# Softmax probabilities of two graph layers scaled on ScalarE instead of VectorE, with a new order of jobs

## The diff under test

The job b_p1 (b_p2) is cut in two. VectorE keeps the reciprocal of the row sums, as a job of its own, b_r1 (b_r2). The product goes to ScalarE, as two activations with a scale per partition, one for each graph.

```diff
@@ ScalarE
+                elif kind in ("b_p1", "b_p2"):
+                    k = kind[-1]
+                    gate.wait_ge(*end_of(f"b_r{k}", q))
+                    for g in range(G):
+                        ins = start(act(prob[q][:, g, :], prob[q][:, g, :], ACT.Copy, scale=rtotal[k][q][:, g:g + 1]))
+                    ins.then_inc(done[kind], 1)
@@ VectorE
-                elif kind in ("b_p1", "b_p2"):
+                elif kind in ("b_r1", "b_r2"):
                     k = kind[-1]
                     gate.wait_ge(*end_of(f"b_exp{k}", q))
-                    link(start(eng.reciprocal(rtotal[k][q][:, :], total[k][q][:, :])))
-                    start(eng.tensor_tensor(prob[q][:, :, :], prob[q][:, :, :],
-                                            rtotal[k][q][:, :].unsqueeze(2).broadcast_to([P, G, P]), ALU.mult))\
-                        .then_inc(done[kind], 1)
+                    start(eng.reciprocal(rtotal[k][q][:, :], total[k][q][:, :])).then_inc(done[kind], 1)
```

```diff
-    a_hi.0.1 a_hi.0.0 w0_hi.0.0 a_lo.0.1 p_scale.0.0 w0_lo.0.0 a_lo.0.0 w0_hi.0.1 w0_lo.0.1 a_V.0.0@3 a_vout.0.0
-    w0_hi.0.2 a_V.0.1@0 a_vout.0.1 a_split.0.0 a_hi.1.0 w0_lo.0.2 a_lo.1.0 a_Q.0.1@3 a_Q.0.0@1 a_hi.1.1 a_qout.0.1
-    a_lo.1.1 a_K.0.1@2 a_qout.0.0 a_K.0.0@3 a_rows.0.0@0 a_V.1.0@1 a_hi.2.0 a_hi.2.1 a_lo.2.1 a_lo.2.0 a_kout.0.1
...
+    a_hi.0.1 a_hi.0.0 a_lo.0.0 p_scale.0.0 a_lo.0.1 w0_hi.0.0 w0_lo.0.0 w0_hi.0.1 a_V.0.1@1 s_vec.0.1@3 a_V.0.0@2
+    w0_lo.0.1 s_vecout.0.1 a_Q.0.0@0 a_vout.0.1 w0_hi.0.2 a_vout.0.0 a_hi.1.1 a_hi.1.0 a_Q.0.1@3 w0_lo.0.2 a_K.0.0@1
+    a_qout.0.1 a_kout.0.0 a_lo.1.0 a_lo.1.1 a_K.0.1@2 a_hi.2.1 a_hi.2.0 a_split.0.0 a_lo.2.0 a_kout.0.1 a_V.1.1@3
...
```

More of the change, by code:

```diff
@@ L40 @@
 ORDER = """
-    a_hi.0.1 a_hi.0.0 w0_hi.0.0 a_lo.0.1 p_scale.0.0 w0_lo.0.0 a_lo.0.0 w0_hi.0.1 w0_lo.0.1 a_V.0.0@3 a_vout.0.0
-    w0_hi.0.2 a_V.0.1@0 a_vout.0.1 a_split.0.0 a_hi.1.0 w0_lo.0.2 a_lo.1.0 a_Q.0.1@3 a_Q.0.0@1 a_hi.1.1 a_qout.0.1
-    a_lo.1.1 a_K.0.1@2 a_qout.0.0 a_K.0.0@3 a_rows.0.0@0 a_V.1.0@1 a_hi.2.0 a_hi.2.1 a_lo.2.1 a_lo.2.0 a_kout.0.1
-    a_kout.0.0 a_rowsout.0.0 a_V.1.1@3 a_vout.1.1 a_vout.1.0 a_hi.3.0 A_score.0.0 A_score.0.1 A_max.0.1 a_K.1.1@2
-    s_vec.0.1@1 a_K.1.0@3 a_split.1.0 a_hi.3.1 a_Q.1.1@0 A_max.0.2 s_vecout.0.1 A_exp.0.1 A_turn.0.1@1 A_max.0.3
@@ L46 @@
[L46 to L95, removed]
@@ L96 @@
-    c_stats.3.0 c_centre.3.0 c_zn.3.1 c_guess.3.0 c_zn.3.0 c_gain.2.0""".split()
+    a_hi.0.1 a_hi.0.0 a_lo.0.0 p_scale.0.0 a_lo.0.1 w0_hi.0.0 w0_lo.0.0 w0_hi.0.1 a_V.0.1@1 s_vec.0.1@3 a_V.0.0@2
+    w0_lo.0.1 s_vecout.0.1 a_Q.0.0@0 a_vout.0.1 w0_hi.0.2 a_vout.0.0 a_hi.1.1 a_hi.1.0 a_Q.0.1@3 w0_lo.0.2 a_K.0.0@1
+    a_qout.0.1 a_kout.0.0 a_lo.1.0 a_lo.1.1 a_K.0.1@2 a_hi.2.1 a_hi.2.0 a_split.0.0 a_lo.2.0 a_kout.0.1 a_V.1.1@3
+    a_K.1.1@1 a_rows.0.0@2 a_qout.0.0 a_V.1.0@0 A_score.0.0 a_rowsout.0.0 a_kout.1.1 A_score.0.1 a_hi.3.0 A_max.0.3
@@ new lines @@
+    a_vout.1.1 a_vout.1.0 a_hi.3.1 a_lo.2.1 A_exp.0.3 a_K.1.0@2 a_Q.1.1@1 a_kout.1.0 A_max.0.0 A_max.0.2 a_lo.3.0
+    a_qout.1.1 a_lo.3.1 a_V.2.0@3 a_V.2.1@0 A_turn.0.3@2 A_exp.0.2 A_mul.0.3 a_vout.2.1 a_K.2.1@1 a_split.1.0
+    p_prod.0.0 A_max.0.1 A_exp.0.0 a_bias.3.0 a_bias.0.0 a_kout.2.1 p_prod.0.1 s_qk.0.1@0 a_Q.1.0@2 a_K.2.0@1
+    A_exp.0.1 a_qout.1.0 s_qkout.0.1 p_vec.0.1 a_vout.2.0 a_kout.2.0 a_bias.1.0 A_turn.0.1@2 A_turn.0.2@3 a_rows.1.0@0
+    A_mul.0.2 a_rowsout.1.0 w_hi.0.0 A_turn.0.0@1 A_score.1.0 A_score.1.1 A_mul.0.0 A_mul.0.1 a_V.3.1@0 a_split.2.0
@@ new lines @@
+    A_max.1.0 a_vout.3.1 A_exp.1.0 A_max.1.1 p_vec.0.0 A_max.1.3 A_max.1.2 a_Q.2.1@3 A_sum.0.0@1 w_hi.0.3 a_qout.2.1
+    A_exp.1.2 A_val.0.0@2 A_inv.0.0 a_Q.2.0@3 A_exp.1.1 A_turn.1.0@0 A_div.0.0 A_mul.1.0 a_qout.2.0 A_exp.1.3 w_lo.0.0
+    a_bias.2.0 p_mask.0.0 a_rows.2.0@2 s_qk.0.0@1 A_turn.1.2@3 A_res.0.1 a_rowsout.2.0 b_hi.0.1 A_res.0.0 b_lo.0.1
+    A_turn.1.3@0 b_hi.0.0 s_qkout.0.0 A_score.2.0 A_score.2.1 b_lo.0.0 A_mul.1.2 a_V.3.0@3 A_max.2.1 A_turn.1.1@1
+    A_mul.1.1 p_mask.3.0 a_vout.3.0 a_split.3.0 w_lo.0.3 b_t.0.1@2 w_hi.0.1 b_y.0.1@3 b_t.0.0@1 A_mul.1.3 b_tout.0.1
@@ new lines @@
+    b_yout.0.1 A_sum.1.0@2 A_max.2.0 A_exp.2.1 A_max.2.3 A_max.2.2 A_val.1.0@0 b_tout.0.0 A_exp.2.2 A_exp.2.0
+    A_inv.1.0 b_y.0.0@1 b_yout.0.0 A_turn.2.1@3 A_div.1.0 A_exp.2.3 p_prod.0.2 b_S.0.0@2 A_res.1.0 b_hi.1.0 A_res.1.1
+    a_rows.3.0@0 a_rowsout.3.0 A_mul.2.1 A_turn.2.2@1 b_sout.0.0 b_lo.1.0 A_mul.2.2 A_turn.2.0@3 A_score.3.0
+    A_score.3.1 A_mul.2.0 b_exp1.0.0 A_turn.2.3@2 b_hi.1.1 b_lo.1.1 w_hi.0.4 b_r1.0.0 b_y.1.0@0 w_hi.0.5 b_p1.0.0
+    b_t.1.0@1 b_PT.0.0@3 A_max.3.2 A_max.3.1 A_mul.2.3 A_max.3.0 A_exp.3.2 b_tout.1.0 b_yout.1.0 A_sum.2.0@2
@@ new lines @@
+    b_ptout.0.0 A_max.3.3 b_ctx.0.0@3 w_hi.0.2 A_val.2.0@0 A_inv.2.0 b_stats.0.0 b_y.1.1@2 A_div.2.0 p_mask.2.0
+    A_res.2.0 A_exp.3.0 b_t.1.1@1 A_exp.3.3 b_guess.0.0 A_turn.3.2@0 b_zn.0.0 A_mul.3.2 b_yout.1.1 b_tout.1.1
+    A_turn.3.3@2 b_hi.2.0 A_res.2.1 A_exp.3.1 b_S.1.0@1 A_turn.3.0@3 A_mul.3.3 b_lo.2.0 A_mul.3.0 A_turn.3.1@0
+    A_mul.3.1 b_y.2.0@2 b_hi.2.1 p_mask.1.0 b_sout.1.0 b_xT.0.0@3 b_lo.2.1 b_x2.0.0 A_sum.3.0@0 b_yout.2.0 w_lo.0.1
+    A_inv.3.0 b_exp1.1.0 b_r1.1.0 A_val.3.0@2 A_div.3.0 b_t.2.0@1 s_vec.0.3@3 b_p1.1.0 b_tout.2.0 b_t.2.1@0 A_res.3.0
@@ new lines @@
+    s_vecout.0.3 b_tout.2.1 b_y.2.1@3 b_hi.3.0 A_res.3.1 b_PT.1.0@1 b_ptout.1.0 b_xT.0.1@0 b_x2.0.1 b_S.2.0@2
+    b_yout.2.1 w_lo.0.4 b_hi2.0.0 b_ctx.1.0@0 b_lo.3.0 b_sout.2.0 b_stats.1.0 b_hi.3.1 b_lo.3.1 b_t.3.0@3 p_vec.0.2
+    b_exp1.2.0 b_hi2.0.1 b_lo2.0.0 b_tout.3.0 b_guess.1.0 b_lo2.0.1 b_t.3.1@1 b_y.3.0@2 b_tout.3.1 b_r1.2.0 b_zn.1.0
+    b_yout.3.0 b_y.3.1@3 b_yout.3.1 b_S.3.0@1 b_f.0.1@2 b_p1.2.0 b_f.0.0@3 b_PT.2.0@0 w_lo.0.5 b_fout.0.1 b_sout.3.0
+    b_xT.1.0@2 b_xT.1.1@1 b_fout.0.0 b_kb.0.0@3 b_x2.1.0 b_ptout.2.0 b_kbout.0.0 w_lo.0.2 b_x2.1.1 b_hi2.1.0
@@ new lines @@
+    b_exp1.3.0 b_ctx.2.0@0 b_stats.2.0 b_hi2.1.1 b_r1.3.0 b_exp2.0.0 b_lo2.1.0 b_lo2.1.1 b_r2.0.0 b_guess.2.0
+    b_f.1.0@2 b_p2.0.0 b_fout.1.0 b_zn.2.0 b_f.1.1@1 b_RT.0.0@3 b_rtout.0.0 b_o.0.1@2 b_oout.0.1 b_p1.3.0 b_xT.2.0@0
+    b_PT.3.0@3 b_fout.1.1 b_o.0.0@1 b_ptout.3.0 b_xT.2.1@2 b_x2.2.0 b_hi2.2.0 b_x2.2.1 b_hi2.2.1 b_lo2.2.0 b_kb.1.0@3
+    c_hi.0.1 b_lo2.2.1 b_oout.0.0 c_hi.0.0 b_ctx.3.0@0 b_f.2.0@1 b_kbout.1.0 b_f.2.1@3 c_lo.0.1 b_exp2.1.0 c_lo.0.0
+    c_Q.0.1@2 b_stats.3.0 b_fout.2.0 b_guess.3.0 b_fout.2.1 b_r2.1.0 b_zn.3.0 b_p2.1.0 c_qout.0.1 c_Q.0.0@1 c_K.0.0@3
@@ new lines @@
+    c_qout.0.0 b_RT.1.0@2 c_kout.0.0 b_rtout.1.0 c_K.0.1@1 b_xT.3.1@0 b_kb.2.0@2 b_kbout.2.0 b_xT.3.0@3 c_kout.0.1
+    C_score.0.0 b_x2.3.1 b_x2.3.0 b_hi2.3.1 C_score.0.1 C_max.0.1 b_hi2.3.0 C_max.0.2 b_o.1.1@1 b_o.1.0@0 b_exp2.2.0
+    b_oout.1.0 b_r2.2.0 C_max.0.0 b_oout.1.1 b_lo2.3.1 c_V.0.0@2 C_exp.0.1 c_hi.1.0 b_p2.2.0 b_lo2.3.0 c_hi.1.1
+    c_lo.1.0 c_lo.1.1 b_f.3.1@3 b_fout.3.1 b_f.3.0@0 b_RT.2.0@1 c_K.1.0@3 c_vout.0.0 b_rtout.2.0 b_o.2.0@1 b_fout.3.0
+    b_oout.2.0 C_turn.0.1@0 p_prod.0.3 c_kout.1.0 b_o.2.1@3 c_V.1.0@1 C_exp.0.2 c_hi.2.0 C_max.0.3 C_exp.0.3
@@ new lines @@
+    c_vout.1.0 C_mul.0.1 c_lo.2.0 b_kb.3.0@2 b_oout.2.1 c_hi.2.1 b_kbout.3.0 c_Q.1.1@3 C_turn.0.3@0 p_vec.0.3
+    c_Q.1.0@1 c_qout.1.1 C_exp.0.0 c_qout.1.0 b_exp2.3.0 C_mul.0.3 c_K.1.1@2 C_turn.0.2@3 C_turn.0.0@1 C_mul.0.2
+    b_r2.3.0 C_score.1.0 c_kout.1.1 b_p2.3.0 c_bias.1.0 c_lo.2.1 C_score.1.1 C_mul.0.0 C_max.1.3 c_Q.2.0@3 b_RT.3.0@1
+    b_rtout.3.0 c_K.2.0@0 C_max.1.2 C_max.1.1 c_qout.2.0 C_sum.0.0@1 C_exp.1.3 c_kout.2.0 C_val.0.0@2 c_K.2.1@0
+    C_max.1.0 C_inv.0.0 C_exp.1.1 b_o.3.0@3 b_o.3.1@1 C_div.0.0 b_oout.3.0 c_kout.2.1 C_turn.1.3@0 b_oout.3.1
@@ new lines @@
+    C_mul.1.3 C_exp.1.0 C_exp.1.2 c_Q.2.1@3 c_qout.2.1 c_ohi.0.0 c_ohi.0.1 C_turn.1.0@2 C_turn.1.1@0 C_turn.1.2@1
+    c_hi.3.0 c_hi.3.1 C_mul.1.0 C_score.2.0 C_score.2.1 C_mul.1.1 C_mul.1.2 c_lo.3.0 c_bias.0.0 C_max.2.0 C_max.2.2
+    C_sum.1.0@3 C_exp.2.0 C_val.1.0@2 c_lo.3.1 C_inv.1.0 C_div.1.0 C_max.2.3 C_exp.2.2 c_olo.0.1 c_olo.0.0 c_Q.3.0@0
+    c_O.0.0@1 c_ohi.1.1 c_K.3.0@2 c_qout.3.0 c_ohi.1.0 C_turn.2.0@0 C_exp.2.3 C_max.2.1 c_stats.0.0 C_mul.2.0
+    c_kout.3.0 C_turn.2.2@3 c_K.3.1@2 C_turn.2.3@0 c_guess.0.0 C_exp.2.1 c_olo.1.0 C_mul.2.2 c_kout.3.1 c_Q.3.1@3
@@ new lines @@
+    c_qout.3.1 C_turn.2.1@2 c_zn.0.0 C_mul.2.3 C_mul.2.1 C_score.3.0 C_score.3.1 C_max.3.2 c_V.2.0@0 c_norm.0.0
+    C_max.3.1 C_max.3.3 c_olo.1.1 C_exp.3.2 C_sum.2.0@1 c_vout.2.0 C_max.3.0 C_inv.2.0 C_val.2.0@2 C_exp.3.3
+    C_turn.3.3@0 C_turn.3.2@3 c_O.1.0@1 C_mul.3.3 C_mul.3.2 C_div.2.0 C_exp.3.0 C_exp.3.1 c_stats.1.0 c_ohi.2.0
+    c_guess.1.0 c_ohi.2.1 C_turn.3.1@2 C_turn.3.0@0 c_V.3.0@3 C_mul.3.1 C_mul.3.0 c_gain.0.0 c_zn.1.0 c_olo.2.0
+    c_olo.2.1 c_bias.2.0 C_sum.3.0@2 c_vout.3.0 c_bias.3.0 C_inv.3.0 C_sum.3.1@0 C_inv.3.1 c_O.2.0@3 c_norm.1.0
@@ L99 @@
+    C_val.3.1@0 C_val.3.0@2 c_stats.2.0 c_guess.2.0 C_div.3.1 C_div.3.0 c_ohi.3.1 c_ohi.3.0 c_olo.3.1 c_zn.2.0
```

(2 more changed lines are left out.)

## The program it belongs to

```python
# layer 1 (the second)
q = node_fts @ Wq + bq
k = node_fts @ Wk + bk
scores = jnp.einsum('bod,bid->boi', q, k) / denom
mask = rel_edges == 0
scores = jnp.where(mask, -1e+18, scores)
attn = jax.nn.softmax(scores, axis=2)
attn = jnp.where(mask, 0.0, attn)
ctx = jnp.einsum('boi,bie->boe', attn, node_fts) @ Wc
x = node_fts + ctx
...                                  # layer norm over the features
# layer 2 (the third)
feat_proj = jnp.einsum('bnh,oh->bno', feats, fc_w) + fc_b
q = jnp.einsum('bnh,oh->bno', feat_proj, q_w) + q_b
k = jnp.einsum('bnh,oh->bno', feat_proj, k_w) + k_b
logits = q + jnp.swapaxes(k, 2, 1)
masked = logits + (1.0 - adj_mat) * NEG_INF
masked = jnp.where(masked >= 0, masked, LEAKY_SLOPE * masked)
atten = jax.nn.softmax(masked, axis=-1)
out = jnp.einsum('bnm,bmh->bnh', atten, feat_proj)
return out + feats
```

## Baseline

| | |
|---|---|
| time, median of 3 runs | 144.56 us (144.17 to 144.73) |
| the profiled execution | 144.74 us, its span 142.4 us |
| spans of the 8 cores | 141.1 to 142.4 us |
| TensorE matmuls (PE) | 129.7 us busy, 91% |
| VectorE (DVE) | 110.9 us busy, 78% |
| ScalarE (ACT) | 104.2 us busy, 73% |
| GpSimd (POOL) | 69.9 us busy, 49% |
| chain that ended last | PE 67%, DVE 17%, DMA 5%, issue 4%, ACT 2% |

### Its profile

How to read it: one execution, slowest core, us unless ns; L and a number is a source line. 1 busy time by engine, 2 the same in 40 slices (tenths; PEclk the granted TensorE clock), 3 DMA queues, 4 the chain that set the end, 5 groups by cost and what they waited for, 6 DMA issues and landing times.

```text
span 142.4 us, 3936 instructions; the slowest of 8 cores (141.1 to 142.4 us)
## 1 busy us (share of the span) xinstructions
PE 129.7 (91%) x1468; PEld 115.9 (81%) x1468; DVE 110.9 (78%) x292; ACT 104.2 (73%) x342; POOL 69.9 (49%) x106
## 2 busy tenths in 40 slices
PE   5988999999999999999987999999999999998900
PEld 5887988788889899899776799999979898987600
DVE  4430655898799999979899978783899889989980
ACT  3397897998898966694866889998696955934520
POOL 1036697999669532269270613806106415440670
PEclk9999999999999999999999999999999999999995
DMA  3989989200000000000000000000000000200014
GB/s 96 222 209 302 342 249 284 82 0 5 5 0 5 0 0 5 0 0 2 5 0 2 0 0 5 0 0 5 0 5 0 7 0 0 75 3 2 27 47 147
DMA packets 4050, 7.60 MB, mean 53 GB/s; under 512 B 576, under 2 KB 1856, under 8 KB 3904
## 3 DMA queue, kind: packets, MB, share of 16 engines
q1 hardware_dynamic: 3888, 7.34, 17.3%
q10 hardware_dynamic: 144, 0.02, 0.1%
HBM read 6.31 MB, written 1.05 MB: 52 GB/s over the span
## 4 chain that ended last, share of the span: by engine, by line
PE 67%; DVE 17%; DMA 5%; issue 4%; ACT 2%; SPq 2%; DVEq 0%
PE psum L799 53%; PE psum L802 14%; DMA xT<-xT_in 5%; DVE negmax L616 3%; DVE stats L687 2%; DVE pT L629 2%; SPq L325 2%; DVE half L694 1%; DVE rsquare L702 1%; DVE w0k L663 1%; DVE inverseT L647 1%; DVE mv L690 1%; DVE rstd L706 1%; DVE turned L643 1%; ACT w0k L533 1%
## 5 line engine op out<-in xcount | busy, mean ns | idle before, releaser
L517 ACT ACTIVATE expS<-psum,negmax 128x128 f32<-128x128 f32 x128 | 35.8, 402 | 2.5 <-DVE negmax L616 2.4
L377 POOL TENSOR_TENSOR loT<-xT,hiT 128x256 fp32r<-128x256 f32 x22 | 16.2, 751 | 26.2 <-ACT hiT L468 26.1
L616 DVE TENSOR_REDUCE negmax<-psum 128x4 f32<-128x512 f32 x32 | 20.7, 683 | 8.3 <-PE psum L799 8.3
L629 DVE SCALAR_TENSOR_TENSOR pT<-adjT,psum 128x512 f32<-128x512 f32 x32 | 21.2, 680 | 4.8 <-PE psum L802 4.7
L802 PE MATMUL psum<-ident,expS 128*128 128x128 f32 x128 | 18.3, 274 | 0.0
L802 PEld LDWEIGHTS psum<-ident,expS 128*128 128x128 f32 x128 | 14.6, 140 | 1.2 <-issue 0.2
L468 ACT ACTIVATE hiT<-xT 128x256 fp32r<-128x256 f32 x24 | 9.4, 422 | 3.3 <-DMA xT<-xT_in 3.0
L483 ACT ACTIVATE qT<-psum,columns 128x256 f32<-128x256 f32 (+1 forms) x14 | 7.3, 533 | 3.6 <-PE psum L799 3.5
L799 PE MATMUL psum<-kT,qT 32*128 32x128 f32 x256 | 9.4, 283 | 0.0
L404 POOL TENSOR_TENSOR xT<-xT,outT 128x256 f32<-128x256 f32 x8 | 5.7, 732 | 7.2 <-DVE outT L655 7.2
L799 PE MATMUL psum<-pT,v 128*32 128x128 f32 x256 | 8.7, 273 | 0.7 <-DVE outT L655 0.7
(11 more groups left out here) (195 smaller groups left out, 393.5 us busy)
## 6 DMA issues: line engine op xcount, KB each, us to landing
xT<-xT_in SPq DMA_DIRECT2D x4, 256.0 KB, 7.0
w<-w_in SPq DMA_DIRECT2D x1, 1024.0 KB, 12.5
w<-w_in SPq DMA_DIRECT2D x1, 769.0 KB, 9.9
out<-row SPq DMA_DIRECT2D x3, 256.0 KB, 2.6
adjT<-adjT_in SPq DMA_DIRECT2D x4, 128.0 KB, 10.0
adj<-adj_in SPq DMA_DIRECT2D x4, 128.0 KB, 10.0
rows<-rows_in SPq DMA_DIRECT2D x1, 512.0 KB, 10.7
w0v<-w0v_in SPq DMA_DIRECT2D x1, 258.0 KB, 3.3
```

Of the source, the lines that this page charges most:

```text
L377: start(eng.tensor_tensor(loT[q][:, n], xT[q][:, n], hiT[q][:, n].bitcast(fp32), ALU.subtract))\
L517: last = start(act(expS[:, t % EXPS, m, :], tiles[:, n, m // G, m % G, :], ACT.Exp, bias=negmax[:, n, m:m + 1]))
L616: start(eng.reduce_max(negmax[:, n, :], tiles[:, n].rearrange("p c g j -> p (c g) j"), axis=AX.X, negate=True)).then_inc(done[kind], 1)
L629: start(eng.scalar_tensor_tensor(out=pT[:, t % OUTS].rearrange("p c g i -> p c (g i)"), in0=merged(adjT[q][:, :, :]), scalar=least, in1=ps ...
```

## Timing with the edit

Slower: a run takes 1.0% more time than it did.

| | before | changed |
|---|---|---|
| time, median of 4 runs | 144.64 us (144.17 to 144.96) | 146.48 us (145.32 to 147.02) |
| ratio | | 1.0103, 95% interval 1.0057 to 1.0149 |
| the profiled execution | 144.74 us, span 142.4 us | 146.05 us, span 143.7 us |
| spans of the 8 cores | 141.1 to 142.4 us | 141.1 to 143.7 us |

The kernel became 1.0% slower.

What follows compares the result with a forecast made beforehand. The prediction took TensorE to bound the kernel nearly throughout. From 144.56 us it took 0.8 us in the middle and 0.3 us at the start, and added 0.3 us of exposed latency: 143.8 us, range 142.3 to 145.8 us.

Steps and rivals of the forecast that it cites:

- TensorE bounds the kernel nearly throughout, so only its idle time can be won: Whole kernel: TensorE is busy all 10 us from 80 to 100 us, 8.59 us from 70 to 80 us.
- VectorE loses 3.4 us and ScalarE gains 4.5 us: Softmaxes: VectorE loses eight products of 425 ns, 3.4 us; ScalarE gains sixteen 128x128 activations, estimated at 4.5 us.
- the way to the transposes grows by 0.3 us for each softmax, mostly hidden: From sums to transposes: 0.42 us becomes about 0.7 us, 2.2 us over eight softmaxes, mostly hidden behind other matmuls.
- 0.8 us of the 1.4 us idle from 70 to 80 us come back: Softmaxes of layers 1 and 2: about 0.8 us of TensorE's 1.4 us idle returns; 0.65 us waited on the product.
- 0.3 us come back at the start: Before the first query projection TensorE waits 0.45 us; a constant job between first projections fills some gaps, gaining 0.3 us.
- 0.3 us of exposed latency: Softmaxes: of 2.2 us added latency between sums and transposes, 0.3 us was set against the gains.
- The prediction's rival: From 80 to 100 us and just before, half of ScalarE's extra 4.5 us reaches TensorE: 146.5 us; slower by over 0.5%: 0.28.

## Review

### Why the prediction was wrong

**The main cause of the outcome is a wait for a load that the new order brought in.** Two weight products of GpSimd read a broadcast load, `rows`, and the new order has GpSimd reach the first near 18 us, where the kernel before started its first job on `rows` at 23.3 to 24.8 us. The load lands 8.8 to 13.8 us after its issue, at 16.8 to 21.8 us, by core. Where it is late, GpSimd stands up to 3.6 us, VectorE stands 3.7 us behind it at a sum whose first reader, a projection of the third layer, starts at 70.9 us, and TensorE, fed by VectorE's later jobs, loses 1.8 us between 20 and 40 us (1.0 us on the two cores that waited 2.5 and 2.7 us). Such cores ended at 142.7 to 143.7 us, the others at 141.1 to 141.7 us, and the slowest core is the time. With the order of jobs kept and only the loads reordered, so that the part of `rows` that these products read comes earlier, the ratio to the kernel before went from 1.0103 to 0.9976 (0.9956 to 0.9996). With the loads kept and three jobs put later, the two products and VectorE's sum over the second, it went to 1.000 (0.9974 to 1.0027).

That an in-order engine passes such a wait on is what the rows show; the Trainium skill, page "TensorE: Matmul & The Clock Gate", section "Architectural detail: the array is 16× 32×32, not 1× 128×128", says that the queues of ScalarE, VectorE and GpSimd are strictly first in, first out, and the trace agrees: VectorE did nothing for 3.73 us ahead of that sum.

**Step: TensorE bounds the kernel nearly throughout, so only its idle time can be won.** Right, and one-sided: it was read as a limit of the gain, not as a warning that a new wait upstream can make TensorE idle where it was not.

**Step: VectorE loses 3.4 us and ScalarE gains 4.5 us.** Right for ScalarE, which went from 104.3 to 108.6 us (means of the eight cores). VectorE went from 110.7 to 106.8 us, 3.9 us, of which the products account for 3.4.

**Step: the way to the transposes grows by 0.3 us for each softmax, mostly hidden.** Hidden in the changed kernel, where nobody waited for the product. The 0.3 us is the least of it: from the start of the reciprocal to the end of the product it took about 0.6 us in the kernel before, and in the changed one 0.86 to 0.89 us in three of the eight softmaxes and 1.0 us and more in the others, where ScalarE came to the product late (core 1 of both). That it is hidden holds for that order only. With the old order and the product on ScalarE the kernel took 149.10 us, 3.0% over the kernel before: ScalarE stood 2.5 us waiting for reciprocals and TensorE's weight loads 2.8 us waiting for the product. With a near copy of the new order, its three early jobs on `rows` put later, the kernel took 148.18 us with the product on VectorE and 145.48 us with it on ScalarE. So move and order fit each other: either alone costs 2 to 3%.

**Step: 0.8 us of the 1.4 us idle from 70 to 80 us come back.** Wrong: 0.1 us did. From 60 to 80 us TensorE was busy 18.42 us before and 18.55 us after, each the mean of eight cores. The wait of 0.65 us on the product went, and others took its room, here TensorE's waits from 50 to 105 us on core 1 of the changed kernel:

```profile
PE psum L803 <- ACT hiT L469: 0.5, 1, 0.5
PE psum L803 <- ACT w L556: 0.5, 1, 0.5
PE psum L806 <- DVE nm L674: 0.3, 1, 0.3
PE psum L806 <- DVE row L714: 0.2, 1, 0.2
```

ScalarE and VectorE are named in turn, which reads as one way from layer to layer in which a shorter link leaves the wait to the next. No run tests that reading, and the order was replaced at the same time.

**Step: 0.3 us come back at the start.** Low: TensorE was busy for 17.4 us of the first 20 before and 18.0 us after, each the mean of eight cores. But the end gave as much back. TensorE's waits ahead of the last output projections, before (core 1) and after (core 1):

```profile
130.31 0.65 PE L799 MATMUL psum<-pT,v 128*32 128x128 f32 x16 [0.67 <-DVE outT L655]
...
132.34 0.50 PE L799 MATMUL psum<-W3o_hi,hiT 128*128 128x256 f32 x2 [0.26 <-ACT hiT L564]
```
```profile
132.60 0.51 PE L803 MATMUL psum<-W3o_hi,hiT 128*128 128x256 f32 x2 [1.53 <-ACT hiT L571]
```

0.93 us became 1.53 us.

**The step that failed.** The sum had three terms, 0.8 us of gain in the middle, 0.3 us at the start and 0.3 us of exposed latency, while the order was replaced as a whole. It put the cost of the rest of the new order at nothing without a reason: no term asked, for each load, whether its first reader now comes before it lands. The runs showed a wait of 2.5 to 3.6 us on three cores there, worth 1.3% of the time. The forecast of 143.8 us was 0.5% under the kernel before; with the wait taken out by the earlier load the changed kernel was 0.24% under it (0.04 to 0.44%), and with the three jobs put later not measurably under it, so the gains were overrated too, by half or more. The prediction's rival, that half of ScalarE's 4.5 us reaches TensorE, was given as 146.5 us (144.56 and 2.25 make 146.8; 146.5 comes out only if the gain of 0.3 us at the start is kept). It meets the measured 146.48 us by luck: ScalarE is as busy in the kernel with the earlier load, 108.8 us, and that one is not slow.

**Open.** How the 0.24% divides between the product's move and the rest of the order was not separated. Why a wait of 2.5 us is swallowed in the old order (in the kernel before with its three jobs on `rows` brought forward, a core with that wait ended at 142.1 us) and costs about a microsecond in the new one (142.7 to 142.8 us) was not tried. Nor is every long core a wait for `rows`: one run of the kernel before took 146.90 us with a single core at 145.3 us, and it has no trace.

### What to carry to other kernels

When jobs are reordered, list for each load its landing time on every core, the latest above all, and the time at which its first reader is now reached; a reader brought forward to the typical landing time waits on the cores where the load is late, and the slowest core is the time. On engines that take jobs in order, a constant that is needed late should not stand ahead of work that TensorE waits for, and a job should not be moved to another engine without giving it a new place. A gap of the busiest engine that ends on several engines in turn should not be booked as won when the work of one of them gets shorter; here 0.1 of 0.8 us came back.

### What the runs showed of the hardware

The landing of one and the same load spread over 8.8 to 13.8 us between cores of one run, with the order of issue fixed; the runs do not show what decides it.

A small operation of VectorE was held while a GpSimd operation ran. The scaled variance `half` of 128x2, 0.17 us where no GpSimd operation outlasted it, took 1.31 us once in the kernel before and 0.57 us once in the changed one. In the kernel before it started at 73.06 us on core 7, where GpSimd's timeline has

```profile
73.05 1.29 POOL L423 TENSOR_TENSOR W3v_lo<-w,W3v_hi 128x512 fp32r<-128x512 f32 x1
```

In the changed kernel, core 1, the timelines of GpSimd and of VectorE have

```profile
79.38 2.18 POOL L378 TENSOR_TENSOR loT<-xT,hiT 128x256 fp32r<-128x256 f32 x3 [0.28 <-ACT hiT L469]
```
```profile
81.01 0.57 DVE L698 TENSOR_SCALAR half<-mv 128x2 f32<-128x2 f32 x1
```

Both end 0.02 to 0.03 us behind the GpSimd operation (74.37 behind 74.34, 81.58 behind 81.56, the end of the last of three). The same operation on 128x1 was not held: it took its usual 0.15 us at 136.42 us on core 7 of the kernel before, inside a GpSimd operation that ran from 135.49 to 136.75 us. The Trainium skill, page "SBUF — State Buffer", section "Who interferes with whom", says that VectorE in a two-port mode and GpSimd contend for a shared port pair, which one holds for a whole instruction while the other fully blocks, and names tensor_scalar among the operations that can enter such a mode; the trace agrees for the form of 128x2. That puts the tiny operation of 1.31 us, which the prediction counted into the gap from 70 to 80 us, down to GpSimd's place in the order and not to VectorE's load.
